# Window attention behind a group norm: another order of the work within a pipelined step

## The edit

In TensorE's step t, the first half of the output projection is that of unit t-5, behind the first q, where it was that of unit t-4 at the end of the step; the second half moves behind the second k; and the scores of t come ahead of the attended values of t-4. VectorE begins its step with the low part of the attended values (of unit t-5, then the same unit as the residual's) and the reciprocal, and the residuals follow. ScalarE does the exponentials ahead of the copy of the attended values. The count of dummy steps of the semaphore of the first half, `LEAD_P`, and the two places behind the loops follow suit. No instruction is made larger or smaller.

```diff
@@ -55,7 +55,7 @@
 
     LEAD = 2
     TAIL = NUNIT - 4
-    LEAD_P = (LEAD + 2, LEAD + 5)
+    LEAD_P = (LEAD + 5, LEAD + 5)
     VALUES_FROM, ATTEND_FROM = 1, 2
 
     ctx = ExitStack()
@@ -420,15 +420,15 @@
                                ACT.Copy).then_inc(s_oh if u < TAIL else s_o, 1)
 
             steps([(copy_first_k, 0), (copy_first_q, 0), (copy_second_q, 0), (copy_second_k, 0),
-                   (normalise, -2), (copy_attended, -4), (next_high_part, 2), (exp, -1),
+                   (normalise, -2), (next_high_part, 2), (exp, -1), (copy_attended, -4),
                    (copy_first_v, -2), (copy_second_v, -2)], NUNIT - 1)
             copy_first_k(NUNIT - 1)
             copy_first_q(NUNIT - 1)
             copy_second_q(NUNIT - 1)
             copy_second_k(NUNIT - 1)
             normalise(NUNIT - 3)
+            exp(NUNIT - 2)
             copy_attended(NUNIT - 5)
-            exp(NUNIT - 2)
             copy_first_v(NUNIT - 3)
             normalise(NUNIT - 2)
             copy_second_v(NUNIT - 3)
@@ -568,16 +568,16 @@
             def step(turn, t):
                 first_k(t)
                 first_q(t)
-                project_second(t - 5)
+                project_first(t - 5)
                 second_q(t)
                 second_k(t)
+                project_second(t - 5)
+                scores(t)
                 with pe.If(turn >= ATTEND_FROM):
                     attend(t - 4)
-                scores(t)
                 with pe.If(turn >= VALUES_FROM):
                     first_v(t - 2)
                     second_v(t - 2)
-                    project_first(t - 4)
 
 
             pe.wait_ge(s_w, 48)
@@ -626,6 +626,7 @@
 
 
 
+            project_first(TAIL - 1)
             project_second(TAIL - 1)
             with pe.Fori(0, 2) as late:
                 pe.wait_ge(s_att, 1).then_inc(s_att, -1)
@@ -762,8 +763,9 @@
                                   rden[:, u % 2, :].unsqueeze(1).broadcast_to([P, NH, PN]),
                                   ALU.mult).then_inc(s_last, 1)
 
-            steps([(add_first_residual, -5), (add_second_residual, -5), (reciprocal, -2),
-                   (low_of_attended, -4), (max_of_heads, 0), (subtract_max, 0)])
+            steps([(low_of_attended, -5), (reciprocal, -2), (add_first_residual, -5),
+                   (add_second_residual, -5), (max_of_heads, 0), (subtract_max, 0)])
+            low_of_attended(TAIL - 1)
             add_first_residual(TAIL - 1)
             add_second_residual(TAIL - 1)
             dve.wait_ge(s_tail, 2).then_inc(s_res, 2)
```

## The program it belongs to

```python
def _gn(v, G=32, eps=1e-5):             # group norm, 4 channels to a group
    g = v.reshape(B_, G, C_ // G, H_, W_)
    m = jnp.mean(g, axis=(2, 3, 4), keepdims=True)
    s = jnp.var(g, axis=(2, 3, 4), keepdims=True)
    return ((g - m) / jnp.sqrt(s + eps)).reshape(v.shape)

# for each window, w_qkv is (384, 128), w_proj is (128, 128)
qkv = einsum('bcxy,oc->boxy', windows(_gn(x)), w_qkv)     # q, k, v: 49 tokens, 4 heads, 32
scores = einsum('bnhd,bmhd->bnmh', q, k) * 32 ** -0.5
attn = softmax(scores, axis=-1)                           # over the heads
o = einsum('bnmh,bmhd->bnhd', attn, v)
out = x + einsum('bchw,oc->bohw', back(o), w_proj)
```

## The kernel as it stood

| | before |
|---|---|
| time, median of 3 runs (lowest to highest) | 643.24 us (642.18 to 643.45) |
| profiled execution: time; span on its slowest core | 640.42 us; 638.6 us |
| TensorE busy (matmuls) | 567.0 us, 89% |
| VectorE busy | 576.0 us, 90% |
| ScalarE busy | 459.7 us, 72% |
| GpSimd busy | 537.5 us, 84% |
| GpSimd's normalisation of the attention, one | 3.54 us (3544 ns) |
| VectorE's reciprocal, one | 2.60 us (2603 ns) |

### Profiler output for the unedited kernel

How to read it: one execution, slowest core, us unless ns; L and a number is a source line. 1 busy time by engine, 2 the same in 40 slices (tenths; PEclk the granted TensorE clock), 3 DMA queues, 4 the chain that set the end, 5 groups by cost and what they waited for, 6 DMA issues and landing times. The chain is left out here.

```text
span 638.6 us, 42109 instructions; the slowest of 8 cores (637.1 to 638.6 us)
## 1 busy us (share of the span) xinstructions
PE 567.0 (89%) x19213; PEld 522.5 (82%) x19213; DVE 576.0 (90%) x524; ACT 459.7 (72%) x643; POOL 537.5 (84%) x277
## 2 busy tenths in 40 slices
PE   0754187999999999999999999999999999999997
PEld 0553156899999999999999999999999999999985
DVE  3877866899999999999999999999999999999986
ACT  0001006888888888888888888888888888888882
POOL 9002004999999999999999999999999999999993
PEclk9976679999999999999999999999999999999999
DMA  8999910000333333333333333311111111110013
GB/s 240 338 329 329 337 61 1 1 33 36 87 97 101 101 101 101 101 101 101 101 101 101 101 101 101 101 51 51 51 50 50 51 50 50 50 51 37 34 72 112
DMA packets 13276, 64.85 MB, mean 102 GB/s; under 512 B 1472, under 2 KB 3392, under 8 KB 13248
## 3 DMA queue, kind: packets, MB, share of 16 engines
q1 hardware_dynamic: 13248, 64.56, 31.3%
HBM read 38.86 MB, written 25.69 MB: 101 GB/s over the span
## 5 line engine op out<-in xcount | busy, mean ns | idle before, releaser
L317 POOL TENSOR_TENSOR att<-expd,rden 128x1568 f32<-128x1568 f32 x63 | 223.2, 3544 | 0.0
L734 DVE RECIPROCAL rden<-den 128x392 f32<-128x392 f32 x64 | 166.6, 2603 | 12.3 <-POOL den L310 6.6
L283 POOL TENSOR_TENSOR xn_low<-pixels,xn_high 128x784 fp32r<-128x784 f32 x64 | 119.1, 1862 | 41.2 <-ACT xn_high L343 41.2
L303 POOL TENSOR_TENSOR half<-expd 128x784 f32<-128x784 f32 x64 | 121.3, 1896 | 7.7 <-ACT expd L410 7.5
L529 PE MATMUL ps_scores<-queries,keys 32*64 32x49 f32 x8448 | 102.9, 231 | 22.5 <-issue 10.3
L529 PEld LDWEIGHTS ps_scores<-queries,keys 32*64 32x64 f32 x8448 | 96.2, 132 | 30.7 <-issue 30.7
L719 DVE TENSOR_REDUCE smax<-ps_scores 128x392 f32<-128x1568 f32 x64 | 113.8, 1778 | 8.0 <-PE ps_scores L529 8.0
L726 DVE TENSOR_TENSOR expd<-smax,ps_scores 128x1568 f32<-128x1568 f32 x64 | 114.4, 1787 | 2.2
L539 PEld LDWEIGHTS ps_out<-att,values 49*32 49x32 f32 x7936 | 78.5, 105 | 24.7 <-issue 24.7
L410 ACT ACTIVATE expd<-expd 128x1568 f32<-128x1568 f32 x64 | 96.2, 1503 | 0.8 <-DVE expd L726 0.8
L539 PE MATMUL ps_out<-att,values 49*32 49x49 f32 x7936 | 85.4, 213 | 6.6 <-issue 4.2
(11 more groups left out here) (81 smaller groups left out, 977.4 us busy)
## 6 DMA issues: line engine op xcount, KB each, us to landing
pixels<-x SPq DMA_DIRECT2D x47, 784.0 KB, 18.4
out<-pixels SPq DMA_DIRECT2D x30, 784.0 KB, 5.2
out<-pixels SPq DMA_DIRECT2D x8, 196.0 KB, 1.9
pixels<-x SPq DMA_DIRECT2D x4, 196.0 KB, 21.1
w_qkv<-w_qkv_t SPq DMA_DIRECT2D x1, 192.0 KB, 8.1
w_proj<-w_proj_t SPq DMA_DIRECT2D x1, 64.0 KB, 8.2
group<-group_mean SPq DMA_DIRECT2D x1, 64.0 KB, 8.5
```

The source lines that it names most:

```text
L283: pool.tensor_tensor(xn_low[:, u % RING, :], unit_pixels(u), plain(xn_high[:, u % RING, :]), ALU.subtract).then_inc(s_low, 1)
L303: pool.tensor_tensor(half[:, :, :], a[:, 0:2, :], a[:, 2:4, :], ALU.add).then_inc(s_half, 1)
L317: pool.tensor_tensor(att[:, u % RING, :, :], expd[:, u % EXPS, :, :], rden[:, u % 2, :].unsqueeze(1).broadcast_to([P, NH, PN]), ALU.mult). ...
L734: dve.reciprocal(rden[:, u % 2, :], den[:, u % 2, :]).then_inc(s_r, 1)
```

## Timing with the edit

Run time went up by 9.9%.

The changed kernel takes 706.38 us (median of 4 runs, 705.5 to 707.44) against 643.24 us: a ratio of 1.0985, 95% interval 1.097 to 1.1001. That is 63.1 us slower; 681 us were forecast, with 692 us as the upper bound. Times are of fast executions: one of the four with the late wait put last took 733.35 us, with one die at a lower granted clock, and is left out.

A forecast was written before the change was run, and what follows sets the result against it. GpSimd bounded the kernel at 8.25 us a step; a new ring of 8.9 to 9.0 us would cost some 58 steps 0.65 us each, 38 us, plus 0.5 us at the tail: 681 us, 8 times in 10 between 667 and 692.

The forecast's parts named there:

- the ring over VectorE: Per step: low part, projection, second q, second k, copy of k, scores, maximum, subtraction, next low part; closed by the new order.
- What bounds the kernel before: In the 64 pipelined steps GpSimd, busy 198.1 of 200 us, sets 8.25 us a step; TensorE and VectorE hardly behind.
- pure order can only lose there: In the loop no work is added or removed and GpSimd's step is not shortened: little to win; slower 0.91, faster 0.05.
- The length of that ring: Ring over VectorE: 8.38 us of work plus six handovers, an estimated 0.5 to 0.6 us: 8.9 to 9.0 us per step.
- the 58 steps of the forecast: Of the 64 pipelined steps, some 58 were expected to lose 0.65 us each, 38 us.
- The second ring: First q waits for the copy of the second values, one projection having moved from before it: about 8.8 to 8.9 us.
- The exponentials ahead help a chain that had slack: On ScalarE, exponentials ahead of the copy of attended values were said to help a chain with slack; no size given.
- The other outcome that was named: Handovers overlap nearly wholly, GpSimd keeps setting 8.25 us and the time stays at 643 us; within 0.2%: chance 0.04.

## Afterwards

### Why the prediction was right in direction and wrong in size

**The main cause.** The changed kernel takes 706.4 us instead of 643.2 because TensorE's new order closes two rings of waits that are both longer than the 8.27 us that GpSimd's work needs for a step. Both hold the wait ahead of the scores for the copy of the second k. Before, the attended values (1.37 us) stood between the second k and the scores; now only half a projection (0.53 us) does, and the scores' weights wait 0.69 us instead of 0.24. The longer ring, 9.30 us, runs besides through VectorE's low part, for which the projection waits 0.30 us, and it sets the step. The other, an estimated 9.06 us, is TensorE's own order: half a projection no longer stands between the value projection and the first k and q, and the first q waits 0.42 us for the copy of the second values, where it waited for nothing. With 0.16 us less ahead of the attended values (0.17 for 0.33), TensorE waits 1.01 us more in a step (0.42 + 0.30 + 0.45 - 0.16), and the step grew from 8.27 to 9.30 us.

Four runs show how this divides. With the first half of the projection behind the second q, VectorE's low part was ready 0.64 us before its use, and the kernel still took 700.6 us. With both halves behind the second k it was ready 1.53 us before its use, and the kernel took 692.4 us, with TensorE waiting for copies ahead of the first q, the second q and the second k (the last two waits belong to that order alone). So most of the loss stays without the ring over VectorE, and the waits for ScalarE's copies cost what they last: with the wait ahead of the scores 0.15 us shorter and nothing else edited, the step fell by about 0.15 us and the kernel took 696.0 us; with the copy of the second values cut from 0.60 to 0.28 us in the kernel that took 692.4 us, the step fell by 0.31 us and it took 673.9 us. No run puts the attended values back ahead of the scores, so what each copy has in the 63.1 us is read from the traces and not measured.

**What bounds the kernel before: right.** GpSimd was busy 198.1 of 200 us and the step was its 8.27 us. The forecast that pure order can only lose there held: GpSimd was idle for 22.7 of 200 us after the change, with its work the same.

**The new ring over VectorE: right that it is closed and sets the step, but most of the loss stays without it.** The prediction put the loss on the ring from the low part over projection, second q, second k, copy, scores, maximum and subtraction to the next low part. In the changed kernel all its steps follow each other closely and add up to the measured 9.30 us. But TensorE's order without it is nearly as long. With the first half of the projection one triple of passes later, the time fell by 5.8 us only, to 700.6 us, at 9.17 us a step. With that half ahead of the first q, where the ring is longer, the step went to 10.31 us and the time to 766.7 us. So of the 1.03 us a step, this ring adds 0.24 us to what the other would cost by the trace of the changed kernel; moving the projection gave 0.13 of them, as the second q got a wait of its own there.

**The length of that ring: the step that failed, a term that was mis-sized.** It was put at 8.38 us of work and 0.5 to 0.6 us of handovers, 8.9 to 9.0 us, and the sum took 8.90. Measured in the changed kernel, the work is 8.55 us: low part 0.98 (0.91 forecast), projection 0.62 and second q 0.55 (0.54 each), second k 0.69, copy 0.59, scores 1.54, maximum 1.79, subtraction 1.79. The handovers are 0.75 us: 0.22 to the low part, 0.14 to the projection's first matmul, 0.04 to the copy, 0.29 to the scores' first matmul, 0.03 to the maximum and 0.03 to the subtraction. The handover from the copy to the scores is the largest of them, and 0.15 us of it came from an order of waits: with the late wait put last, nothing else edited, it fell by 0.15 us and the kernel took 696.0 us. The Trainium skill, Perfetto Trace Analysis, section Identifying Dependency Chains, says that an instruction that waits on several engines may have separate semaphore instructions placed ahead of it for the further conditions. In this kernel the waits are written one by one; the 0.26 us against 0.11 us from the end of the copy to the weights agree with their being passed one after the other. The error in the step, 0.38 us (1.03 less 0.65), times the 58 steps of the forecast is 22 us, and three more steps at 1.03 us are 3 us: the 25 us between 681 and 706. One part of the ring is not forced: the wait for the low part stands ahead of all three passes of the projection, and only the third reads the low part. No run has it ahead of the third.

**The second ring: rightly seen, and put too short.** The prediction named the wait of the first q for the copy of the second values, and put that ring at 8.8 to 8.9 us, as a side remark without its terms. By the trace of the changed kernel it is about 9.06 us, so even without the ring over VectorE the step would be longer than the 8.90 us of the forecast.

**"The exponentials ahead help a chain that had slack": wrong for the changed kernel.** With ScalarE's old order alone put back (the copy of the attended values ahead of the exponentials), it takes 812.7 us. The residuals, moved behind the reciprocal, tie the next attended values to the sums of the exponentials, and that chain has no slack once the copy of the attended values has to wait for the swapped scores. The prediction looked for rings in the engines whose order moved most, and did not ask what the change would be without this smaller part.

**The other outcome that was named,** that handovers overlap and GpSimd goes on setting 8.25 us, did not happen: the step is 9.30 us and GpSimd is idle for 22.7 of 200 us.

The Trainium skill, Perfetto Trace Analysis, section Optimization Strategy, advises to look at the gaps of the engine that matters and at which semaphore each waits for. This case agrees, with a caution: in the changed kernel VectorE's gap was the longest (1.09 us a step ahead of the maximum), and the cause was in TensorE's three shorter ones, of 0.42, 0.30 and 0.69 us.

### What to carry to other kernels

In a software pipeline, list for each in-order engine what stands between a product and the use of its copy; taking an independent 1.4 us stage out of such a place, and half a projection into it, made the wait for a copy of 0.59 us longer by 0.45 us in every step. Where two rings are within a few per cent of each other, opening one gives only their difference (here 5.8 us of 63), so work out the second before crediting the first. Of several waits ahead of one instruction, put the one that comes last at the end: it was worth 10.4 us here.

### What the runs showed of the hardware that was not expected

- A fulfilled wait behind the late one costs time: 0.15 us on TensorE, the difference between 0.26 and 0.11 us from the end of the copy of the second k to the scores' first weight load.
- The first matmul behind a wait is longer to its successor: the projection's first pass began at 357.69 and the next at 357.95, 0.26 us, where unwaited passes of the same size stood 0.18 us apart (358.31 to 358.49).
- VectorE's low part took 0.98 us (mean 976 ns) as the first behind a wait and 0.91 us (911 ns) behind the reciprocal, while the pair of residuals, which changed places with it, went from 1.04 to 0.97 us. The 0.07 us seem to belong to the place and not to the operation; no run isolated this.
- The copy of values took 0.60 us for 512 columns and 0.28 us for 128: 0.32 us for 384 columns, so an estimated 0.17 us of such a copy do not depend on its size, if the rest grows evenly with the columns.
- A lower clock cost almost nothing where TensorE had long waits: with ScalarE's old order put back, core 0 had a mean granted clock of 0.82 between 200 and 400 us, between its levels of 1.2 and 2.4 GHz, and core 6 had 1.00, the upper one. They issued 5216 and 5222 matmuls in that stretch, and their spans were 813.2 and 809.8 us.
